# Slot 1's pair sums dealt into slot 0's start-up chain, empty matmuls in TensorE's gaps, tile 1 turned two contractions later

**Trace summary.** How to read it: one execution, slowest core, us unless ns; L and a number is a source line. 1 busy time by engine, 2 the same in 40 slices (tenths; PEclk the granted TensorE clock), 3 DMA queues, 4 the chain that set the end, 5 groups by cost and what they waited for, 6 DMA issues and landing times.

```text
span 690.9 us, 12134 instructions
## 1 busy us (share of the span) xinstructions
PE 670.8 (97%) x4742; PEld 272.9 (39%) x4742; DVE 500.2 (72%) x515; ACT 304.7 (44%) x526; POOL 393.2 (57%) x462
## 2 busy tenths in 40 slices
PE   5799999999999999999999999999999999999997
PEld 5523333343334433343334333343334333343355
DVE  7657787968897494878887576678888568486950
ACT  0454354454446442544454442544444543433143
POOL 6777777777777777737776774727777111101000
PEclk9889999999999999999999999999999999999999
DMA  9307677765785757537675765537676664556700
GB/s 150 43 8 153 126 144 138 142 120 108 148 149 98 135 109 134 114 63 147 134 156 101 134 138 108 93 79 146 134 147 133 128 130 80 89 108 126 135 4 1
DMA packets 94610, 78.33 MB, mean 113 GB/s; under 512 B 53123, under 2 KB 62585, under 8 KB 94537
## 3 DMA queue, kind: packets, MB, share of 16 engines
q1 hardware_dynamic: 81741, 74.02, 55.2%
q0 software_dynamic: 12032, 3.10, 3.8%
q10 hardware_dynamic: 780, 0.43, 0.2%
HBM read 9.34 MB, written 3.15 MB: 18 GB/s over the span
## 4 chain that ended last, share of the span: by engine, by line
PE 87%; DVE 6%; SPq 2%; DMA 2%; ACT 1%; issue 1%; DVEq 0%; ACTq 0%
PE acc L913 45%; PE acc L882 8%; PE ring L860 5%; PE misc L932 4%; DVE prod L685 4%; PE misc L943 3%; PE ring L961 3%; PE ring L874 3%; PE misc L921 2%; SPq L265 2%; PE misc L851 2%; PE ring L1210 2%; DMA x1w<-x 2%; PE ring L952 2%; PE acc L904 2%; PE ring L953 1%
## 5 line engine op out<-in xcount | busy, mean ns | idle before, releaser
L685 DVE TENSOR_TENSOR prod<-ring,x1w 128x1024 f32<-128x1024 f32 x384 | 443.2, 1217 | 138.4 <-PE ring L860 120.4
L331 POOL DMA_INDIRECT emb<-in_table,idx x376 | 356.7, 949 | 149.2 <-issue 145.7
L913 PE MATMUL acc<-prod,w 128*64 128x512 f32 x1536 | 366.4, 602 | 0.4 <-DVE prod L685 0.2
L913 PEld LDWEIGHTS acc<-prod,w 128*64 128x64 f32 x1536 | 97.2, 136 | 189.8 <-issue 146.5
L377 ACT ACTIVATE squares<-ring 120x1024 f32<-120x1024 f32 (+1 forms) x75 | 76.7, 1025 | 173.2 <-PE ring L874 138.3
L882 PE MATMUL acc<-squares,w 120*64 120x512 f32 x288 | 76.4, 615 | 0.3 <-ACT squares L377 0.2
L431 ACT ACTIVATE gram<-misc 128x400 f32<-128x400 f32 x64 | 51.2, 904 | 38.0 <-PE misc L932 32.5
L313 POOL TENSOR_TENSOR halves<-x 128x256 f32<-128x256 f32 x20 | 15.2, 761 | 91.9 <-ACT x L390 47.1
L364 ACT ACTIVATE x0p<-misc 48x256 fp32r<-48x256 f32 x120 | 45.3, 378 | 9.6 <-PE misc L851 7.3
L860 PEld LDWEIGHTS ring<-x0p,wide 48*128 48x128 f32 x192 | 18.0, 184 | 78.0 <-issue 62.5
L860 PE MATMUL ring<-x0p,wide 48*128 48x512 f32 x192 | 48.1, 498 | 0.1
(11 more groups left out here) (120 smaller groups left out, 422.2 us busy)
## 6 DMA issues: line engine op xcount, KB each, us to landing
x1w<-x SPq DMA_DIRECT2D x248, 256.0 KB, 5.1
emb<-in_table,idx POOLq DMA_INDIRECT x376
x_rows<-emb_t SPq DMA_DIRECT2D x16, 192.0 KB
diag<-x_rows SPq DMA_DIRECT2D x128, 24.0 KB
w<-in_w SPq DMA_DIRECT2D x3, 384.0 KB
wt<-in_wt SPq DMA_DIRECT2D x1, 512.0 KB
wt1a<-in_wt SPq DMA_DIRECT2D x1, 256.0 KB
tables<-in_table ACTq DMA_DIRECT2D x3, 78.1 KB
```

Source lines behind the costliest of these rows:

```text
L331: nc.gpsimd.indirect_dma_start(out=emb[:, t % 2, f, :], out_offset=None, in_=x["tables"][f], in_offset=bass.IndirectOffsetOnAxis(ap=idx[:, ...
L685: nc.vector.tensor_tensor(prod[:, (STEPS * q + s) % NZ, :], ring[n % 2].rearrange("p k c -> p (k c)"), x1w[:, q % 2, h, :], ALU.mult).then ...
L913: m = nc.tensor.matmul(acc[q % 2][H * k:H * k + H, :], w1[:, h * FGS + f, :], z[:, k * BLK:(k + 1) * BLK], start=s == 0, stop=s == STEPS - 1)
```

**Timings so far.**

| | before |
|---|---|
| time, median of 3 (lowest to highest) | 694.84 us (694.47 to 694.96) |
| the profiled execution: time, span | 692.68 us, 690.9 us |
| busy: PE, DVE, ACT, POOL | 670.8, 500.2, 304.7, 393.2 us |
| chain that ended last: PE, DVE | 87%, 6% |
| L913 `contract`: matmuls, busy | 1536, 366.4 us (0.24 us each) |
| L860 `spread_x0`: matmuls, busy | 192, 48.1 us (0.25 us each) |

**Reference program.**

```python
e = jnp.stack([tbl_0[ids[:, 0]], ..., tbl_23[ids[:, 23]]], axis=1)   # (2048, 24, 16)
for W in (W0, W1, W2):                       # Xk starts as X0 = e
    Wr = W.reshape(24, H_prev, 64)
    Xk = jnp.einsum('bfd,bhd,fho->bod', X0, Xk, Wr)
    outs.append(Xk.sum(axis=2))
h = jnp.concatenate([jnp.concatenate(outs, axis=1), dense_ctx], axis=1)
y = relu(relu(h @ W_top1 + b_top1) @ W_top2 + b_top2) @ W_top3
```

**Modification.** The pair sums of slot 1 go through the two ring buffers and the `misc` pair between the steps of slot 0 (TensorE and ScalarE both in a new order), with a semaphore `first_weighed` that tells ScalarE when a chunk of squares of slot 0 has been read. Three empty matmuls of 256 to 512 columns (`keep_warm`) are put behind the turn of tile 0 (two) and between its pair sums (one). The turn of tile 1 moves behind the first two contractions of slot 1.

```diff
@@ scalar: square(p, c, b)
-                if c == 0 and p > 0:
+                if p == 1 and c < 2:
+                    act.wait_ge(first_weighed, c + 1)
+                elif p == 1:
+                    act.wait_ge(x1_ready, 1)
+                if c == 0 and p > 1:
                     act.wait_ge(x1_ready, p)
@@ scalar: order
             square(0, 2, None)
+            square(1, 0, 0)
             copy_x1(0)
-            for h in range(HGS):
-                copy_x1w(h, ring[1] if h % 2 else pair)
-            for c in range(3):
-                square(1, c, None)
+            square(1, 1, 1)
+            copy_x1w(0, pair)
+            copy_x1w(1, ring[1])
+            square(1, 2, None)
+            copy_x1w(2, ring[1])
+            copy_x1w(3, pair)
             copy_x1(1)
@@ tensor: layer1(p, c)
                 if c == last:
                     m.then_inc(x1_ready, 1)
+                elif p == 0:
+                    m.then_inc(first_weighed, 1)
@@ tensor: slot_zero()
-                pe.wait_ge(x1w_spread, 3)
-                add_pairs(1, 0, None)
                 contract(0, 0)
-                pe.wait_ge(x1w_spread, 4)
-                spread_x0(1)
-                pe.wait_ge(squared, 4)
-                add_pairs(1, 1, None)
-                layer1(1, 0)
-                pe.wait_ge(squared, 5)
-                add_pairs(1, 2, None)
-                layer1(1, 1)
-                layer1(1, 2)
                 contract(0, 1)
-                contract(0, 2)
                 pe.wait_ge(multiplied, products_of(0))
                 spread_x0(2)
-                for s in range(3, 8):
+                for s in range(2, 8):
                     contract(0, s)
@@ tensor: slot_one()
-                turn(1)
                 pe.wait_ge(x1_copied, 2)
                 contract(1, 0)
                 contract(1, 1)
                 pe.wait_ge(multiplied, products_of(2))
                 spread_x0(4)
+                turn(1)
                 contract(1, 2)
@@ tensor: new
+            def keep_warm(rows):
+
+                nc.tensor.matmul(acc[0][:, 0:rows * H], ident[:, :], w1[:, 0:rows, :].rearrange("p c o -> p (c o)"), start=True, stop=True)
@@ tensor: order
             turn(0)
+            keep_warm(8)
+            keep_warm(4)
             pe.wait_ge(w0_copied, 1)
...
             add_pairs(0, 0, 0)
             add_pairs(0, 1, 1)
+            keep_warm(4)
             pe.wait_ge(turn_copied, 1)
             pe.wait_ge(turn_helped, 2)
             add_pairs(0, 2, None)
+            pe.wait_ge(squared, 1)
+            add_pairs(1, 0, 0)
             for c in range(3):
                 layer1(0, c)
+            pe.wait_ge(squared, 4)
             spread_x0(0)
+            add_pairs(1, 1, 1)
             pe.wait_ge(x1_copied, 1)
             spread_x1(0, pair)
+            pe.wait_ge(squared, 5)
             spread_x1(1, ring[1])
             pe.wait_ge(x1w_spread, 1)
-            spread_x1(2, pair)
+            add_pairs(1, 2, None)
+            layer1(1, 0)
             pe.wait_ge(x1w_spread, 2)
-            spread_x1(3, ring[1])
+            spread_x1(2, ring[1])
+            pe.wait_ge(squared, 6)
+            spread_x1(3, pair)
+            pe.wait_ge(x1w_spread, 3)
+            spread_x0(1)
+            layer1(1, 1)
+            layer1(1, 2)
             slot_zero()
```

More of the change, by code:

```diff
@@ L154, in tower @@
         half_turned = sem("half_turned")
+        first_weighed = sem("first_weighed")
         hi_half, lo_half, turn_half = sem("hi_half"), sem("lo_half"), sem("turn_half")
```

**Predicted.** From about 100 us TensorE bounds the kernel, so only the start-up's handover counts. Early savings vanish waiting for gathers; 694.8 + 2.6 (later turn) + 0.6 (lower clock) = 698.0 us, range 693.5 to 701.0.

**Effect.** Slower: a run takes 0.68% more time than it did.

The changed kernel takes 698.73 us (median of 6 runs, 697.02 to 700.15), the kernel before 694.65 us beside it (6 runs, 693.10 to 695.26). The ratio is 1.0068, with an interval of 1.0051 to 1.0085: slower by 0.68%. The ratios and intervals in this document are those on record, over undisturbed runs, and are not the quotients of the medians (here 1.0059). The profiled execution has a span of 695.2 us and a time of 697.02 us, against 690.9 and 692.68 us.

A forecast was written before the change was run, and what follows sets the result against it.

The forecast's parts named there:

- The empty matmuls double TensorE's speed over the squares of slot 0: Start-up, slot 0: twelve matmuls taking 5.39 us at clock 0.50 would cost half, so slot 0 starts some 2.7 us sooner.
- dealing in brings 2.5 more: Start-up, slot 1: its squares leave the chain's end, about 2.5 us more; its load lands about 5 us sooner.
- Of this nothing is left: VectorE's split of tile 1 waits for gathers landing at 56.93, about 4 us; the products behind still end at 62.04.
- the prediction's strongest way to the other side: Gathers land sooner, or slot 2 does not wait for the turn: up to 3.2 us stays, 691.6 us; faster 0.20.
- The turn waits for two products, a contraction and a spread: Tile 1's turn on TensorE: waits for 62.04, then one contraction and one spread, so 63.5 instead of 60.84.
- A lower clock behind TensorE's longer idle time: TensorE ahead of slot 0's last contraction: longer idle may lower its clock, 0 to 3 us more, 0.6 taken.
- The later turn itself: Tile 1's turn, behind two contractions, comes 2.6 us later and delays slot 2's pair sums, x1 and load.
- No slack up to 100 us: Path from tile 1's turn through slot 2's x1 at 72.31 to the product at 88.27: no slack up to 100 us.

**Why the prediction was right in its range, and which term was too small.**

The prediction was 698.0 us (693.5 to 701.0), slower; measured were 698.73 us, ratio 1.0068 (1.0051 to 1.0085).

The main cause is the later place of tile 1's turn, the transposes by which TensorE makes the tile ready for the pair sums of slots 2 and 3. The turn alone, moved in the kernel before, gives a ratio of 1.0073 (1.0056 to 1.0091); the changed kernel with the turn put back gives 1.0013 (0.9997 to 1.0030). The turn is the head of slot 2's chain (copies of the turned tile, three pair sums, three squares, x1, its load), and in the seven profiled executions (both kernels and five variants of them) the span ends 618.3 to 618.8 us behind the copy of x1 of slot 2.

Point by point:

- *The empty matmuls double TensorE's speed over the squares of slot 0, worth 2.7 us; dealing in brings 2.5 more, so that the load for slot 1 lands some 5 us sooner.* Nearly so: the twelve matmuls took 2.79 us instead of 5.39, but began 0.56 us later, so x1 of slot 0 came 2.0 us sooner (36.69 against 38.72). x1 of slot 1 was copied at 45.68 us instead of 50.06, which is 4.4 us.
- *Of this nothing is left, as VectorE has to split tile 1 first and its gathers aren't moved.* Shown. VectorE stood for 2.17 us ahead of its half of the split, not the 4 forecast. With the turn put back and empty matmuls that hold the clock at 1.00, the dealt-in kernel is no faster than the kernel before: 1.0012 (0.9999 to 1.0024). The landing itself was taken as fixed at 56.93 us; it was at 55.81 in the changed kernel's trace and 55.81 to 57.01 over all seven. So gathers that land sooner, the prediction's strongest way to the other side, happened in that execution, by 1.1 us, and did not make it faster.
- *The turn waits for two products, a contraction and a spread, so it starts at 63.5 us, 2.6 later.* It started at 63.84, but by two errors that nearly cancel. The gathers landed 1.1 us sooner, and the contractions in front of the turn ran at a lower clock: the three of them took 4.55 us, against 3.34 us with the clock at 1.00.
- *A lower clock behind TensorE's longer idle time costs 0 to 3 us; 0.6 taken.* This is the term that was mis-sized. Short empty matmuls in the two idle times, with the turn left late, kept the clock at 1.00 and brought the ratio from 1.0068 to 1.0025 (1.0015 to 1.0035): the clock is 0.43%, about 3 us of 695 (1.6 to 4.4 with both intervals), and 2.0 us by the two profiled spans. The prediction saw only the idle time ahead of the last contraction of slot 0, which comes with the dealt-in work: it is 2.44 us long in the changed kernel and 4.02 with the turn put back, and under 1 us in the kernel before with the turn alone moved. There is a second, 2.21 us long, between the late turn and the pair sums that wait for its copies, and the clock falls behind it too (0.64 and 0.51 from 70 to 74 us), in slot 2's own chain: 12.86 us from turn to x1, 11.55 with the clock held.
- *The later turn itself: 2.6 us.* With the clock held the turn was 2.06 us late (62.90 against 60.84), x1 of slot 2 2.14 us, and the time 0.25%, 1.7 us of 695. So this term was somewhat too large, and the two misses offset each other.
- *No slack up to 100 us.* Shown, as far as seven executions show it, by the constant rest of 618.3 to 618.8 us behind the copy of x1 of slot 2.

So the forecast time rests on a sum whose mechanism held, while its main loss was put on lateness by order where about half of it or more was clock. That it came within 1 us of the measured time is in part luck: one term was too small, the other too large.

What stays open is what the clock costs with the turn early. In the profiled execution of the kernel with the turn put back it fell twice with the turn early (0.50 from 60 to 62 us and 0.52 from 70 to 72), x1 of slot 2 came at 75.52 us, and its runs spread from 692.32 to 696.19 us; with the first idle time filled as well, x1 came at 71.61. The ratios of these two kernels are the same (1.0013 and 1.0012), their medians are not (695.08 and 693.17 us). The mean granted clock of each execution does not settle it: it was 0.990 in the fastest run with the turn put back and 0.993 in the slowest.

**What to carry to other kernels.**

Before work is dealt into an earlier chain, find the next thing that is fixed in time, here a row of gathers issued one by one: what is saved in front of it becomes waiting. An instruction that heads the next stage's chain (here a transpose whose copies the next pair sums wait for) goes first where its input is there, and work with slack fills the time while its result is copied, not the other way round. Where TensorE gets a new wait, cost the work behind the wait at the lower clock too. Fill it with empty work only up to the length of the wait: ten records of filling in a 2.2 us gap took 4.56 us and gave all back.

**What the runs showed of the hardware.**

- TensorE's clock fell after idle times of 2.2 to 4.0 us, and not at once: in the changed kernel it was idle for 2.44 us up to 58.68, still at 1.00 up to 60 us, and at 0.58 and 0.57 in the windows from 60 to 64 us, though it was busy again by then. The length of the idle time alone does not tell. In the kernel with the turn put back the clock fell a second time (0.52 from 70 to 72 us) when the longest idle time since it had come back was 1.12 us; with the short fillings, and in the kernel before, idle times of 1.1 us left it at 1.00.
- In half-microsecond windows of the changed kernel's trace from 56 to 76 us the clock is 0.50 or 1.00 in all but four, and those four stand where it changes. The Trainium skill, "TensorE: Matmul & The Clock Gate", section "Part 1: The HAM clock gate", names two states of this clock, 1.2 GHz for an idle and 2.4 GHz for a busy array; the trace agrees with its 0.50 and 1.00.
- The gathers of tile 1 landed at 55.81 to 57.01 us in all seven traces, although the load for slot 1 started 4.4 us sooner in the changed kernel (46.31 against 50.69 us) and the DMA engines were 0.71 to 0.91 busy there from 48 to 56 us.
